# Layer 0 of a four-layer kernel: router bias as a 65th row, experts' output bias and the output stage moved

**Profile.** The page is one execution under the profiler, slowest core; times in us unless marked ns, Lnnn a source line. Parts: engine busy times, 40 slices in busy tenths (PEclk is TensorE's granted clock), DMA queues, the critical chain, the costliest instruction groups (busy, mean ns, idle before and its releaser), DMA issues. The chain is left out here.

```text
span 2015.2 us, 30793 instructions
## 1 busy us (share of the span) xinstructions
PE 1719.5 (85%) x10655; PEld 1111.6 (55%) x10655; DVE 1420.8 (71%) x2090; ACT 1200.7 (60%) x2046; POOL 1118.3 (55%) x1024
## 2 busy tenths in 40 slices
PE   6737999999577788877789999889999999989988
PEld 3414777788543377634634555555555555555564
DVE  3556777774254799854168888888888888888883
ACT  4374333326236577435358777777877777777860
POOL 1244554541400375212037888788888888888881
PEclk8667999998588999988989999999999999999999
DMA  2102222220100000004117999999889999999992
GB/s 70 35 30 76 79 85 69 84 80 26 32 6 14 13 1 1 1 11 125 43 27 136 159 159 159 163 160 162 160 154 157 159 163 166 160 159 162 164 164 58
DMA packets 632550, 193.08 MB, mean 96 GB/s; under 512 B 591601, under 2 KB 624130, under 8 KB 632398
## 3 DMA queue, kind: packets, MB, share of 16 engines
q1 hardware_dynamic: 624006, 167.56, 46.1%
q0 software_dynamic: 8224, 23.51, 3.9%
q10 hardware_dynamic: 168, 0.06, 0.0%
HBM read 36.90 MB, written 12.48 MB: 25 GB/s over the span
## 5 line engine op out<-in xcount | busy, mean ns | idle before, releaser
L2884 DVE TENSOR_REDUCE half_max<-scores 128x1 f32<-128x1024 f32 x512 | 614.8, 1219 | 131.9 <-PE scores L2666 126.3
L2583 POOL TENSOR_TENSOR p_low<-p,p_high 128x2048 f16<-128x2048 f32 (+15 forms) x256 | 576.3, 2251 | 150.7 <-ACT p_high L2810 126.0
L2666 PE MATMUL scores<-k_high,q_pair 128*128 128x512 f16 x1024 | 303.7, 378 | 66.0 <-ACT p L2795 61.1
L2795 ACT ACTIVATE p<-scores,exp_bias 128x1024 f32<-128x1024 f32 (+7 forms) x384 | 317.4, 861 | 68.5 <-DVE exp_bias L2889 66.3
L2810 ACT ACTIVATE p_high<-p 128x2048 f16<-128x2048 f32 (+15 forms) x256 | 282.6, 1104 | 40.6 <-DMA pT_high<-p_high 32.8
L2666 PE MATMUL scores<-k_low,q_pair 128*128 128x512 f16 x1024 | 304.2, 379 | 0.0
L2686 PEld LDWEIGHTS scores<-v_pair,pT_high 128*128 128x128 f16 x2176 | 149.8, 98 | 103.5 <-issue 61.4
L2686 PE MATMUL scores<-v_pair,pT_low 128*128 128x129 f16 x2176 | 183.9, 220 | 11.5 <-DMA pT_low<-p_low 11.2
L2686 PE MATMUL scores<-v_pair,pT_high 128*128 128x129 f16 x2176 | 186.4, 220 | 3.8 <-DMA pT_high<-p_high 3.6
L2686 PEld LDWEIGHTS scores<-v_pair,pT_low 128*128 128x128 f16 x2176 | 145.2, 98 | 46.7 <-DMA pT_low<-p_low 15.7
L2666 PEld LDWEIGHTS scores<-k_low,q_pair 128*128 128x128 f16 x1024 | 99.2, 97 | 121.7
(11 more groups left out here) (491 smaller groups left out, 3210.1 us busy)
## 6 DMA issues: line engine op xcount, KB each, us to landing
pT_high<-p_high SPq DMA_TRANSPOSE x256, 3.6
pT_low<-p_low SPq DMA_TRANSPOSE x256, 3.7
slots<-zero_row SPq DMA_DIRECT2D x1, 3036.0 KB, 14.1
slot_rows<-slots SPq DMA_DIRECT2D x23, 132.0 KB, 2.4
slots_out<-expert_out SPq DMA_DIRECT2D x23, 128.0 KB, 1.8
w_up<-in_L_ffn_inter_w_dram SPq DMA_DIRECT2D x1, 2048.0 KB, 8.8
x_tokens<-in_L_attn_x_dram SPq DMA_DIRECT2D x4, 256.0 KB, 3.5
dispatched<-moe_rows SPq DMA_DIRECT2D x1, 1024.0 KB, 10.3
```

The lines of the kernel that those rows point to most:

```text
L2583: pool.tensor_tensor(flat(pl[:, buf, b0:b0 + n, :]), flat(p32[:, buf, b0:b0 + n, :]), flat(ph[:, buf, b0:b0 + n, :]), ALU.subtract).then_i ...
L2666: mm = pe.matmul(ps[:, b.start + i, :], q, k[:, par, cs(2 * half + i)], start=start, stop=not start)
L2795: act.activation(flat(p32[:, buf, b0 + first:b0 + first + w, :]), flat(ps[:, banks(p, half), :])[:, 0:w * P], ACT.Exp, bias=bias[:, p:p + ...
L2884: dve.tensor_reduce(mx[:, p % 2, half:half + 1], flat(ps[:, b[half], :]), AX.X, ALU.max, negate=True)\
```

**Old kernel.**

| what | value |
|---|---|
| time, median of 3 runs (lowest, highest) | 2021.64 us (2018.31, 2026.16) |
| profiled execution, its own time | 2017.0 us |
| its span in the profile | 2015.2 us |
| busy share of TensorE, VectorE, ScalarE, GpSimd | 85%, 71%, 60%, 55% |
| VectorE's last instruction of the routing stage ends; first matmul of the next stage | 84.62; 85.47 us |
| projection stage, second half: VectorE copies the turned bias; its next instruction | 143.38; 154.36 us |
| recurrence from 163 to 489 us: TensorE busy, granted clock | 307.02 us, 0.97 |
| recurrence's tail from 489 to 525 us: granted clock | 0.51 |
| 525 to 560.6 us: granted clock | 0.64 |
| last indirect gather issued by GpSimd | 531.50 us |
| output weight's load issued | 539.85 us |
| output stage's first instruction; its 8 projection passes | 542.43; 555.15 us, 3.60 us in all |
| layer 1's first matmul | 560.69 us |

**Reference program.**

```python
xn = _layernorm(x, axis=-1)
x = x + L0_attn(xn) + L0_ffn(xn)

# L0_ffn: router and experts
h = gelu(layernorm(xn @ Wr1 + br1) * ln_scale + ln_bias)         # 64 features
p, i = top_k(softmax(h @ Wr2 + br2), 2);  p = p / sum(p)
expert_mask = sum(one_hot(i, E) * p[..., None], axis=-2)
for e in range(E):
    x12 = xn @ W1[e] + b1[e];  x1, x2 = split(x12, 2)
    y = (x1 * gelu(x2)) @ W2[e] + b2[e]
    output = output + y * expert_mask[:, :, e][:, :, None]

# L0_attn: end of the attention, outs is the recurrence's result
g = outs.reshape(B, S, h, d)
mu = mean(g, axis=(1, 3)); var = mean(square(g), axis=(1, 3)) - square(mu)
y = ((g - mu) * rsqrt(var + 1e-5)).reshape(B, S, 128) * gn_scale + gn_bias
return out_gate * y @ Wo + bo
```

**Patch.** The router's hidden layer gets a 65th row of ones and the logits' weight a 65th row that holds the bias, so one matmul per token tile gives both. The weighted sum of the experts' output biases is no longer added to `x` in the routing stage: the routing weights, turned, are stored to DRAM there, loaded again in the recurrence's stage, and multiplied there with the biases into the banks in which the output is summed. The choice of each tile's input bias moves to the second half of the projection stage, in a buffer that is free there. The output stage becomes the tail of the recurrence's stage: its weight is loaded at the stage's start, the gathers are ordered by token tile with a semaphore for each chunk, and the root is made with Ln and Exp. The store of the routing weights is awaited at the start of the projection stage, by the two engines that write over its source. Cut to its core:

```diff
+                sp.wait_ge(w_copied, 1)
+                sp.dma_start(r.wT, wT[:]).then_inc(r.w_stored, 16)
...
-                    pe.matmul(logits[:, n, :], h[0:R, n * P:(n + 1) * P], wr2, start=True, stop=False)
-                    mm = pe.matmul(logits[:, n, :], m.ones[0:1, :], br2, start=False, stop=True)
+                    mm = pe.matmul(logits[:, n, :], h[0:R + 1, n * P:(n + 1) * P], w.r2[:], start=True, stop=True)
...
-                for c in range(NCH):
-                    if c >= 2:
-                        pe.wait_ge(routed, 2 + c - 1)
-                    else:
-                        pe.wait_ge(rows_copied, 2 * (c + 3))
-                    pe.wait_ge(w_copied, 1)
-                    pe.matmul(rps[:, c % 2, :], w.b2[:], wT[:, cs(c)], start=True, stop=True).then_inc(b_sum, 1)
...
-                for c in range(NCH):
-                    dve.wait_ge(b_sum, c + 1)
-                    dve.tensor_tensor(m.x[:, cs(c)], m.x[:, cs(c)], rps[:, c % 2, :], ALU.add).then_inc(routed, 1)
...
-                link(dve.tensor_tensor(oh[:], place[:].unsqueeze(1).to_broadcast(TE), ex[:, 1, :].unsqueeze(2).to_broadcast(TE),
-                                       ALU.is_equal))
-                link(dve.tensor_tensor(bw[:], w.b1[:].rearrange("p e s t -> p (s t) e").unsqueeze(1).to_broadcast(TX),
-                                       oh[:].unsqueeze(2).to_broadcast(TX), ALU.mult))
-                dve.tensor_reduce(r.b1[:], bw[:], AX.X, ALU.add).then_inc(routed, 1)
+                dve.tensor_tensor(oh[:], place[:].unsqueeze(1).to_broadcast(TE), ex[:, 1, :].unsqueeze(2).to_broadcast(TE),
+                                  ALU.is_equal).then_inc(routed, 1)
...
+        bw = raw[:].rearrange("p i t -> p (i t)")[:, 0:TILES * 2 * FT * EXPERTS]\
+            .rearrange("p (i x e) -> p i x e", x=2 * FT, e=EXPERTS)
...
+                dve.wait_ge(r.w_stored, 16)
...
+                act.wait_ge(r.w_stored, 16)
...
+                TX = [P, TILES, 2 * FT, EXPERTS]
+                dve.tensor_tensor(bw, w.b1[:].rearrange("p e s t -> p (s t) e").unsqueeze(1).to_broadcast(TX),
+                                  w.oh[:].unsqueeze(2).to_broadcast(TX), ALU.mult).then_inc(bias_spread, 1)
+                dve.wait_ge(bias_spread, 1)
+                dve.tensor_reduce(r.b1[:], bw, AX.X, ALU.add).then_inc(bias_picked, 1)
...
+        wT = wa[0:EXPERTS, 0:TOK // (2 * FF), :].rearrange("e b n -> e (b n)")
+        po = (hps[:, 0].rearrange("p s t -> p (s t)"), hps[:, 1].rearrange("p s t -> p (s t)"), dps[:], tps[:])
...
+                sp.dma_start(wo[:], inp["L0_attn_Wo"]).then_inc(wo_loaded, 16)
...
+                sp.wait_ge(down, TILES)
+                sp.wait_ge(r.w_stored, 16)
+                sp.dma_start(wT, r.wT).then_inc(wT_loaded, 16)
+                sp.wait_ge(wT_loaded, 16)
...
-                    k, n = divmod(i, NT)
+                    n, k = divmod(i, 2)
+                    at = k * NT + n
                     pool.indirect_dma_start(out=r.rows[:, k, n, 0:P], out_offset=None, in_=r.expert_rows,
-                                            in_offset=bass.IndirectOffsetOnAxis(ap=r.slot[:, i:i + 1], axis=0),
-                                            bounds_check=TILES * TILE - 1, oob_is_err=False).then_inc(r.gathered, 16)
+                                            in_offset=bass.IndirectOffsetOnAxis(ap=r.slot[:, at:at + 1], axis=0),
+                                            bounds_check=TILES * TILE - 1, oob_is_err=False).then_inc(gathered[n // 4], 16)
 
...
+                pe.wait_ge(hid_ready, PARTS)
+                pe.wait_ge(out_ready, 2 * TILES)
+                pe.wait_ge(features, TILES)
+                pe.wait_ge(wT_loaded, 16)
+                for c in range(NCH):
+                    pe.matmul(po[c], r.b2[:], wT[:, cs(c)], start=True, stop=False)
+                pe.wait_ge(summed, 2)
+                pe.matmul(up[:, 0, 0:2], m.head_ones[:], st[:, 0:2], start=True, stop=True).then_inc(over_heads, 1)
+                pe.wait_ge(wo_loaded, 16)
+                for c in range(NCH):
+                    pe.wait_ge(gathered[c], 16 * 2 * (NT // NCH))
+                    for n in range(4):
+                        for k in range(2):
+                            pe.matmul(po[c][:, n * P:(n + 1) * P], r.rows[:, k, 4 * c + n, 0:P], m.ident[:], start=False, stop=False)
+                    pe.wait_ge(gated, c + 1)
+                    pe.matmul(po[c], wo[:], r.o[:, cs(c)], start=False, stop=True).then_inc(projected, 1)
+
...
+                act.preload_act_table_set(LN_EXP)
+                act.wait_ge(o_ready, NCH)
+                act.activation(r.wo[:, 1, :], r.o[:], ACT.Square, accum_out=st[:, 1:2]).then_inc(summed, 1)
+                act.wait_ge(eps_set, 1)
+                act.wait_ge(var_ready, 1)
+                act.activation(st[:, 4:5], st[:, 4:5], ACT.Ln, bias=epst[:]).then_inc(logged, 1)
+                act.wait_ge(logged, 1)
+                act.activation(st[:, 4:5], st[:, 4:5], ACT.Exp, scale=-0.5).then_inc(inverted, 1)
...
-def l0_output(nc, m, inp, r):
...
-        load_all(nc, [(wo[:], inp["L0_attn_Wo"])])
...
+                dve.memset(epst[:], 1e-5).then_inc(eps_set, 1)
+                dve.wait_ge(o_ready, NCH)
                 dve.tensor_reduce(st[:, 0:1], r.o[:], AX.X, ALU.add).then_inc(summed, 1)
                 dve.wait_ge(over_heads, 1)
-                link(dve.tensor_scalar(st[:, 2:4], ps[:, 0:2], 1.0 / (TOK * HD), None, ALU.mult))
-                link(dve.tensor_tensor(st[:, 4:5], st[:, 2:3], st[:, 2:3], ALU.mult))
-                link(dve.tensor_tensor(st[:, 4:5], st[:, 3:4], st[:, 4:5], ALU.subtract))
-                link(dve.tensor_scalar(st[:, 4:5], st[:, 4:5], 1e-5, None, ALU.add))
-                link(dve.tensor_scalar(st[:, 5:6], st[:, 2:3], -1.0, None, ALU.mult))
-                dve.wait_ge(std_ready, 1)
-                link(dve.reciprocal(st[:, 4:5], st[:, 4:5]))
-                link(dve.tensor_tensor(st[:, 6:7], st[:, 4:5], m.col("L0_attn_gn_scale"), ALU.mult))
-                link(dve.tensor_scalar(r.o[:], r.o[:], st[:, 5:6], st[:, 6:7], ALU.add, ALU.mult))
-                for c in range(NCH):
+                dve.tensor_scalar(st[:, 2:4], up[:, 0, 0:2], 1.0 / (TOK * HD), None, ALU.mult).then_inc(stats, 1)
+                dve.wait_ge(stats, 1)
+                dve.tensor_tensor(st[:, 4:5], st[:, 2:3], st[:, 2:3], ALU.mult).then_inc(stats, 1)
+                dve.tensor_scalar(st[:, 5:6], st[:, 2:3], -1.0, None, ALU.mult).then_inc(stats, 1)
+                dve.wait_ge(stats, 3)
+                dve.tensor_tensor(st[:, 4:5], st[:, 3:4], st[:, 4:5], ALU.subtract).then_inc(var_ready, 1)
+                dve.wait_ge(inverted, 1)
+                dve.tensor_tensor(st[:, 6:7], st[:, 4:5], m.col("L0_attn_gn_scale"), ALU.mult).then_inc(stats, 1)
+                dve.wait_ge(stats, 4)
+                for c in range(NCH):
+                    dve.tensor_scalar(r.o[:, cs(c)], r.o[:, cs(c)], st[:, 5:6], st[:, 6:7], ALU.add, ALU.mult).then_inc(centered, 1)
+                    dve.wait_ge(centered, c + 1)
                     dve.scalar_tensor_tensor(out=r.o[:, cs(c)], in0=r.o[:, cs(c)], scalar=m.col("L0_attn_gn_bias"),
                                              in1=r.gate[:, cs(c)], op0=ALU.add, op1=ALU.mult).then_inc(gated, 1)
                 for c in range(NCH):
                     dve.wait_ge(projected, c + 1)
-                    dve.scalar_tensor_tensor(out=m.x[:, cs(c)], in0=po[:, c, :], scalar=m.col("L0_attn_bo"),
+                    dve.scalar_tensor_tensor(out=m.x[:, cs(c)], in0=po[c], scalar=m.col("L0_attn_bo"),
                                              in1=m.x[:, cs(c)], op0=ALU.add, op1=ALU.add).then_inc(added, 1)
...
+            @block.gpsimd
+            def _(pool):
+                pool.memset(h[R:R + 1, :], 1.0).then_inc(one_set, 1)
...
-                    act.activation(h[:, cs(c)], ps[:, c, :], ACT.Identity, bias=m.col("L0_ffn_br1", 0, R)).then_inc(biased, 1)
+                    act.activation(h[0:R, cs(c)], ps[:, c, :], ACT.Identity, bias=m.col("L0_ffn_br1", 0, R)).then_inc(biased, 1)
...
-        l0_recur(nc, m, r, inp["L0_ffn_W1"], inp["L0_ffn_W2"])
-        l0_output(nc, m, inp, r)
-        nc.clear_and_free_semaphores([r.zeroed, r.scattered, r.gathered])
+        l0_recur(nc, m, inp, r, inp["L0_ffn_W1"], inp["L0_ffn_W2"])
```

More of the change, by code:

```diff
@@ L391, with l0_weights @@
 ROW = P + 4
-def l0_weights(nc, own, inp):
+def l0_weights(nc, own, inp, b2):
     sb = lambda name, shape: own.enter_context(sbuf(nc, name, shape))
@@ L399, in l0_weights @@
         sb("conv_w", [P, 3, 4])
-    w.b1, w.b2 = sb("b_up", [P, EXPERTS, 2, FT]), sb("b_down", [EXPERTS, P])
+    w.b1 = sb("b_up", [P, EXPERTS, 2, FT])
     b1 = inp["L0_ffn_b1"].rearrange("e (s p t) -> s p e t", s=2, t=FT)
@@ L408, in l0_weights, with l0_route @@
                (w.conv[:, 2, :], inp["L0_attn_v_conv"]), (w.b1[:, :, 0, :], b1[0]), (w.b1[:, :, 1, :], b1[1]),
```

(71 more changed lines are left out.)

**Predicted.** The prediction took chains across engines in three stretches of layer 0, not any engine's throughput, as the bound: 8.3 + 12.4 + 12.8 = 33.5 us, so 2021.6 - 33.5 = 1988 us, range 1981 to 1997.

**Effect.** Run time went down by 1.7%.

| | kernel before | changed kernel |
|---|---|---|
| median (lowest, highest) of 4 runs | 2019.97 us (2015.69, 2026.16) | 1984.62 us (1983.25, 1990.92) |
| ratio of the times, 95% interval | | 0.9834 [0.981, 0.9859] |
| profiled execution; its span | 2017.0; 2015.2 us | 1990.92; 1989.1 us |

The account below looks back on a forecast made before the run.

Parts of the forecast that it names:

- The logits: Layer 0's logits: sixteen bias matmuls, each 0.52 us, leave the path that the routing waits for; gain 8.3 us.
- The end of the routing stage: Layer 0, routing's end: ScalarE's weights copy and store issue come last, next stage starts near 73.0, not 85.47; gain 12.4 us.
- The output: Layer 0, recurrence's result to layer 1: merged, TensorE is the limit, 22.9 us instead of 35.7; gain 12.8 us.
- The last gathers: Layer 0's merged tail: their landing, like TensorE's clock there, may move the 12.8 us gain by 5 us each way.
- The forecast's way to a slower kernel: Layer 0's recurrence: TensorE's lower clock in one eighth of it adds 38 us, giving 2026 us; chance of slower 0.02.

**Why the prediction was right.**

**The main cause.** Three chains across engines got shorter, and nothing in layers 1 to 3 overlaps them: 9.8 us went in the logits, 12.2 us at the end of the routing stage and 13.1 us between the recurrence's result and layer 1. That is 35.1 us by the traces, and the medians fell by 35.4 us (2019.97 to 1984.62 us). So close a match is luck, as the interval of the medians runs from 28 to 38 us and the two traces as wholes differ by 26.1 us only.

By cause, from the kernels that undo one part each, the largest part is the output in the recurrence's stage. With the output as stages of its own again, the tail took 35.9 us where it took 18.8 without that (both with the bias sums in the routing stage): 17.1 us in the trace, 14.6 us in the time. They lie in the 17.57 us that VectorE stood idle while the last gathers, the end of the stage and a weight's load went by; from its next instruction to layer 1 it was 18.3 us with the output apart and 18.7 us without. Then come the logits with 9.8 us, the bias sums with 5.0 us net and the moved selection of the input biases with 3.2 us. The four parts make 17.1 + 9.8 + 5.0 + 3.2 = 35.1 us, but they were not all undone from one kernel and don't add up strictly: the moved selection, 3.2 us in the changed kernel, is worth 4.5 us while the bias sums stay in the routing stage (26.84 against 22.38 us). That the output is the largest part rests on the traces: by the medians, putting the logits' bias back as matmuls of its own cost 16.4 us, and giving only the bias row to the kernel before gained 6.4, on either side of the 9.8 of the traces; putting the bias sums back cost 6.9 and the selection 7.4. The times of one kernel move by several microseconds from run to run, so they can't rank parts of this size.

**The logits: right cause, size a little low.** The prediction priced sixteen bias matmuls at the 0.52 us at which one started behind the other, 8.3 us. The stretch fell by 9.8 us, from 16.6 to 6.8. The step that was off is the price of what remains: the sixteen that stay start every 0.43 us, not 0.52. With every 65-row matmul doubled, 32 of them took 13.6 us, where 32 that alternate between 64 rows and one take 16.6 us at the same granted clock of 0.50: each of the alternating ones cost 0.09 us more. The Trainium skill, "TensorE: Matmul & The Clock Gate", section "LDWEIGHTS (loading the stationary operand)", says that the time of a weight load goes by its columns and not by the contraction's depth. The traces agree roughly: a load of 128 columns took a median of 304 ns for one row and 308 ns for 64 (alternating), 333 ns for 65. A bias one row deep so cost as much as the matmul it belonged to; with it as a 65th row the sixteen matmuls start every 0.43 us, faster than when they alternated with it.

**The end of the routing stage: right.** The forecast was 12.4 us from moving the bias sums and the selection out of VectorE's way, and 12.2 were measured. As forecast the stage ended on ScalarE's copy and the issue of the store, the store landed before ScalarE needed its buffer (VectorE was let go at 69.73, ScalarE's first addition started at 70.73), and the selection cost nothing in VectorE's idle time: of 10.82 us idle, 6.90 were left. With the selection alone put back, the stage grew by 3.2 us.

**The output: right, and for the stated reason.** With the output in the recurrence's stage and TensorE as its limit, 22.9 us were forecast from the recurrence's result to layer 1, and 22.7 measured. The bias sums took 7.1 us of TensorE at the lower clock (forecast 7.2), and the statistics' matmul queued 4.0 us behind them. The gathers' and the projection's passes took 13.6 us (forecast 10.07 + 3.6). Small misses offset each other: the bias sums began 0.8 us before the result was there, while the statistics' matmul, 0.45 us, was not in the sum. What the prediction didn't say is that a good part of one term is a move and not a saving: with the sums back in the routing stage that stage grew by 8.9 us and the tail shrank by 3.9. The last gathers, which it feared might move the term by 5 us, were never waited for: the last was issued at 515.34 us, and TensorE worked without a break until 529.1.

**The clock: no loss in the recurrence, a few microseconds elsewhere.** The forecast's way to a slower kernel, TensorE at its lower clock in an eighth of the recurrence, didn't come: the recurrence took 362.0 us before and after, at a granted clock of 0.92 both times. The clock did take 4.3 us in the router norm of the changed kernel's profiled run, which had a granted clock of 0.53 there against 0.89 before; four other kernels with the same instructions in it took 14.2 us each. The Trainium skill, "TensorE: Matmul & The Clock Gate", section "What's actually happening", says that how many matmuls run at the lower level varies from run to run of one kernel; the runs of one kernel agree in their mean granted clock, which went from 0.931 to 0.941 over eight runs of the kernel before with only the bias as a 65th row, while the time went from 2021 to 2003 us. Whether the norm's 18 us would change between runs of one kernel no run shows, as each kernel has one trace.

**What to carry to other kernels.**

Ask of each stage boundary what the first instruction behind it really needs: here a result lay ready for 17.6 us while a stage ended on gathers and a weight was loaded, and doing the output inside the stage was worth more than any other part of the change (17.1 us against 9.8 for the next). When work is moved, price it at its new place as well: bias sums that left a chain of 8.9 us came back as 3.9 us of another. A bias added by a matmul one row deep costs a whole matmul; as one more row of the operand it took the sixteen extra matmuls, and 9.8 us, off the path.

**What the hardware showed that was not expected.**

- Small float32 matmuls that alternate between stationary operands 64 rows and one row deep started every 0.52 us; of one depth (65 rows) every 0.43 us, at the same granted clock of 0.50. What costs the 0.09 us was not tried: the two kinds differ in depth, in the operand loaded, and in that the second adds to what the first wrote.
- In the kernel before, the output weight's load was issued 7.4 us after GpSimd's last gather had ended (532.5 to 539.85 us), though a gather landed 2.6 us after its issue by the median. With the output apart again, and the bias sums in the routing stage, it was 7.4 us too (518.33 to 525.69). What fills the rest of that time is open. In the merged stage it doesn't show: the tail runs 13.6 us beyond the last gather's end at 516.3 us (to 529.9), and layer 1 starts 1.5 us behind it; that it passes in the meantime is inferred and not tested.
